# Graph layer: all 416 edge groups written to ordered places in three regions, each summed while the next is written

### Which function is being tuned?

```python
h = x @ W_in
Wij = ssp(f_ij[:, 0, :] @ W_f1 + b_f1) @ W_f2 + b_f2        # 20 -> 128 -> 128, per edge
x_ij = h[idx_j] * Wij * f_ij_cutoff                          # idx_j = dst, sorted
agg = jax.ops.segment_sum(x_ij, idx_i, num_segments=n_atoms) # idx_i = src, in no order
out = ssp(agg @ W_o1 + b_o1) @ W_o2 + b_o2
return _layernorm(x + out, axis=-1)
```

### What does the change do?

All 416 groups are written to `slots`. They form three regions (168, 132 and 116 groups), and each has its own histogram, its own first slots and its own chunks: 268, 232 and 216, 716 in all. From group 169 on each step also works two chunks, of the region before the one being written; the chunks that remain after the last group run by themselves. A block's sum is stored by a row number worked out on the chip, so that the last chunk of a block lands at the block's own place in one of three ordered arrays, and the last stage reads those with three loads a batch. The accumulating scatters, the merge, the clearing of `accum` and the loads of `src` by section are gone. `ps_w` and `ps_h` get two PSUM banks each.

```diff
-CHAINS = 3
-SORTED = 288
-CHUNKS = SORTED + REAL_BLOCKS
-CHUNKS_PER_GROUP = 3
+REGION_ENDS = (168, 300, GROUPS)
+REGIONS = len(REGION_ENDS)
+FIRST = REGION_ENDS[0]
+OUT_BLOCKS = ROWS // P
+REGION_GROUPS = [e - s for s, e in zip((0,) + REGION_ENDS, REGION_ENDS)]
+REGION_CHUNKS = [g + OUT_BLOCKS for g in REGION_GROUPS]
+CHUNKS = sum(REGION_CHUNKS)
+COUNTED = [-(-g * TILES_PER_GROUP // P) for g in REGION_GROUPS]
+CHUNKS_PER_GROUP = 2
...
+        CHUNK_STEPS = FIRST + 1 + -(-CHUNKS // CHUNKS_PER_GROUP)
+
+        def region(i, c):
+            return sum(group(i, c) >= e for e in REGION_ENDS[:-1]) if isinstance(i, int) else loop_region[0]
...
+        def over_edges(engine, step, lead, lag, with_chunks):
+            done = -lead
+            for r in range(REGIONS + 1):
+                if r < REGIONS:
+                    begin = REGION_ENDS[r - 1] if r else 0
+                    first, last = -(-(begin + lag + RING) // UNROLL), (REGION_ENDS[r] - lead) // UNROLL
+                else:
+                    if not loop_chunks[0]:
+                        break
+                    first, last = -(-(GROUPS + lag + RING) // UNROLL), CHUNK_STEPS // UNROLL
+                loop_region[0] = r
+                for c in range(done, UNROLL * first):
+                    step(0, c)
+                with engine.Fori(first, last) as i:
+                    for c in range(UNROLL):
+                        step(i, c)
+                done = UNROLL * last
+                loop_chunks[0] = with_chunks
+            for c in range(done, (CHUNK_STEPS if with_chunks else GROUPS) + lag):
                 step(0, c)
...
             def load_chunk(i, c, r):
-                if isinstance(i, int) and k == 0:
-                    for n in range(MERGED_SLOTS):
-                        sp.wait_ge(landed[n], ring_uses_in_all(n))
-                    sp.wait_ge(pad_out, 16)
+                if isinstance(i, int) and k in CHUNK_FROM:
+                    for n in range(RING):
+                        sp.wait_ge(landed[n], ring_uses_in_all(n, REGION_ENDS[CHUNK_FROM.index(k)]))
+                    sp.wait_ge(pad_out, 16 * REGIONS)
...
             def store_sum(i, c, r):
+                row = sp.value_load(sum_row[0:1, ds(k, 1)], min_val=0, max_val=SUM_ROWS - P)
                 sp.wait_ge(sum_done, k + 1)
                 sp.nop(nofuse=True)
-                sp.dma_start(block_sums[ds(k * P, P), :], sums[:, slot, :]).then_inc(sum_stored[slot], 16)
+                sp.dma_start(block_sums[ds(row, P), :], sums[:, slot, :]).then_inc(sum_stored[slot], 16)
...
             def acc_load(i, c):
-                for j in range(4):
-                    row = sp.value_load(last_row[0:1, ds(b * 4 + j, 1)], min_val=0, max_val=(CHUNKS - 1) * P)
-                    sp.dma_start(acc_in[j * 32:(j + 1) * 32, c % NODE_SLOTS, CHAINS, :],
-                                 block_sums[ds(row, P), :].rearrange("(p k) f -> p (k f)", k=4)).then_inc(
-                        acc_loaded[c % NODE_SLOTS], 16)
-                for q in range(CHAINS):
+                for q in range(REGIONS):
                     sp.dma_start(acc_in[:, c % NODE_SLOTS, q, :],
-                                 accum[q][ds(b * BATCH, BATCH), :].rearrange("(p k) f -> p (k f)", k=4)).then_inc(
-                        acc_loaded[c % NODE_SLOTS], 16)
+                                 block_sums[ds(b * BATCH + SUM_FROM[q], BATCH), :].rearrange(
+                                     "(p k) f -> p (k f)", k=4)).then_inc(acc_loaded[c % NODE_SLOTS], 16)
...
             for r in range(REGIONS):
+                pe.wait_ge(indicated, 2 * r + 2)
+                if r:
+                    pe.wait_ge(picked_done, 2 * r - 1)
+                for g in range(GROUPS_OF_EIGHT):
+                    for n in range(COUNTED[r]):
+                        last = nc.tensor.matmul(ps_c[0:BLOCKS, g // 8, g % 8 * P // 2:(g % 8 + 1) * P // 2],
...
             def edge_step(windows):
                 def step(i, c):
                     filter_in(i, c + 1)
                     add_chunk(i, c, 0)
                     filter_out(i, c)
-                    merge(i, c - 1)
                     add_chunk(i, c, 1)
                     pick_rows(i, c + 1, windows)
-                    add_chunk(i, c, 2)
                     table_step(i, c)
...
             def edge_step(i, c):
-                sum_step(i, c - 1, 2)
                 hot_step(i, c, 0)
                 rank_step(i, c + 1, 0)
                 pick_step(i, c + 2)
+                sum_step(i, c - 1, 1)
                 rank_step(i, c + 1, 1)
-                same_step(i, c)
+                msg_step(i, c)
                 hot_step(i, c, 1)
+                rank_step(i, c + 1, 2)
                 sum_step(i, c, 0)
-                msg_step(i, c)
-                rank_step(i, c + 1, 2)
-                idx_step(i, c - 1)
-                hot_step(i, c, 2)
-                sum_step(i, c, 1)
                 ssp_step(i, c + 1)
                 rank_step(i, c + 1, 3)
                 slot_step(i, c + 1)
                 table_step(i, c)
```

More of the change, by code:

```diff
@@ L46 @@
 NODE_SLOTS = 4
-CLEAR_BEFORE = 6
-ZERO_ROWS = 10
 PARTS = 3
-MERGED_SLOTS = 3
+RING = 3
 EPS = 1e-5
-SORTED = 288
-SORTED_TILES = SORTED * TILES_PER_GROUP
-SORTED_EDGES = SORTED * GROUP
+REGION_ENDS = (168, 300, GROUPS)
+REGIONS = len(REGION_ENDS)
+FIRST = REGION_ENDS[0]
 HIGH, LOW = 13, 8
 BLOCKS = HIGH * LOW
-REAL_BLOCKS = -(-ATOMS // P)
-CHUNKS = SORTED + REAL_BLOCKS
-CHUNKS_PER_GROUP = 3
+OUT_BLOCKS = ROWS // P
+REGION_GROUPS = [e - s for s, e in zip((0,) + REGION_ENDS, REGION_ENDS)]
+REGION_CHUNKS = [g + OUT_BLOCKS for g in REGION_GROUPS]
+CHUNKS = sum(REGION_CHUNKS)
+CHUNK_FROM = [sum(REGION_CHUNKS[:r]) for r in range(REGIONS)]
+SLOT_FROM = [(sum(REGION_GROUPS[:r]) + r) * GROUP for r in range(REGIONS)]
+SUM_FROM = [(sum(REGION_CHUNKS[:r]) + r * (BLOCKS + 1)) * P for r in range(REGIONS)]
+SUM_ROWS = (CHUNKS + REGIONS * (BLOCKS + 1)) * P
+COUNTED = [-(-g * TILES_PER_GROUP // P) for g in REGION_GROUPS]
+CHUNKS_PER_GROUP = 2
 SLOT_ROW = 132
@@ L64, with gnn_program @@
 assert 0 <= TILES - REAL_TILES < TILES_PER_GROUP
[L65 to L71, removed]
+assert BLOCKS * P > SPARE + P and CHUNKS_PER_GROUP * UNROLL % CHUNK_BUFS == 0
+assert UNROLL % (2 * SECTION_SLOTS) == 0 and UNROLL % RING == 0
+assert all(e % 2 == 0 for e in REGION_ENDS)
+def gnn_program(nc, x_rows, x_cols, dst_row, src_col, dst_col, cut_col, src_turned, rbf_t,
+                w_in, w_f1, b_f1, w_f2, b_f2, w_o1, b_o1, w_o2, b_o2, lane, eye, before, ramp, diag, chunk_rows, out):
     f32, bf16, i16, i32, u32 = (mybir.dt.float32, mybir.dt.bfloat16, mybir.dt.int16,
@@ L92, in gnn_program @@
         span_dram = nc.dram_tensor("span_dram", [1, SECTIONS], f32).ap()
[L93 to L96, removed]
+        counts_dram = nc.dram_tensor("counts_dram", [REGIONS, HIGH, P, LOW], f32).ap()
+        slots = nc.dram_tensor("slots", [(GROUPS + REGIONS) * GROUP, SLOT_ROW], f32).ap()
+        block_sums = nc.dram_tensor("block_sums", [SUM_ROWS, FEAT], f32).ap()
         w_in_sb = sb("w_in_sb", [P, FEAT], f32)
@@ new lines, in gnn_program @@
+        counts = sb("counts", [P, REGIONS, BLOCKS], f32)
+        next_slot = sb("next_slot", [P, REGIONS, BLOCKS], f32)
+        totals = sb("totals", [BLOCKS, REGIONS, P], f32)
+        block_i = sb("block_i", [BLOCKS, 2, REGIONS], i32)
+        block_f = sb("block_f", [BLOCKS, 3, REGIONS], f32)
+        MOST = max(COUNTED)
+        marks = MOST * P * (HIGH + LOW) // 2
+        low_bits = arena[:, marks:marks + sum(COUNTED) * P].bitcast(i32)
+        high_bits = arena[:, marks + sum(COUNTED) * P:marks + 2 * sum(COUNTED) * P].bitcast(i32)
@@ L145, in gnn_program @@
+        high16 = sb("high16", [P, sum(COUNTED) * P], bf16)
+        low16 = sb("low16", [P, sum(COUNTED) * P], bf16)
+        in_high = arena[:, 0:MOST * P * HIGH // 2].bitcast(bf16).rearrange("p (n a i) -> p n a i", a=HIGH, i=LOW)
+        in_low = arena[:, MOST * P * HIGH // 2:MOST * P * (HIGH + LOW) // 2].bitcast(bf16).rearrange(
             "p (n b j) -> p n b j", b=LOW, j=LOW)
-        picked = arena[0:BLOCKS, 0:P * LOW].rearrange("p (n j) -> p n j", j=LOW)
-        picked_sum = arena[0:BLOCKS, P * LOW:P * LOW + P]
@@ L170, in gnn_program @@
         gath_idx = sb("gath_idx", [P, 2, TILES_PER_GROUP], i32)
-        gap = sb("gap", [P, MERGED_SLOTS, TILES_PER_GROUP], f32)
-        az, ez, yz, act1, same = (arena[:, k * 2 * GROUP:(k + 1) * 2 * GROUP].rearrange("p (s e) -> p s e", s=2)
-                                  for k in range(5))
+        az, ez, yz, act1, agg_t = (arena[:, k * 2 * GROUP:(k + 1) * 2 * GROUP].rearrange("p (s e) -> p s e", s=2)
+                                   for k in range(5))
         h_cut = arena[:, 10 * GROUP:12 * GROUP].rearrange("p (s q f) -> p s q f", s=2, q=TILES_PER_GROUP)
@@ L262, in section_loads @@
             return (i * (UNROLL // 2 // SECTION_SLOTS) + (c // 2 // SECTION_SLOTS + 1)) * 16
[L265 to L280, removed]
```

(210 more changed lines are left out.)

393 lines of the change are left out of this document (151 added, 242 removed).

### What did one profiled run look like?

How to read it: one execution, slowest core, us unless ns; L and a number is a source line. 1 busy time by engine, 2 the same in 40 slices (tenths; PEclk the granted TensorE clock), 3 DMA queues, 4 the chain that set the end, 5 groups by cost and what they waited for, 6 DMA issues and landing times. The chain is left out here.

```text
span 2876.1 us, 67953 instructions
## 1 busy us (share of the span) xinstructions
PE 2020.1 (70%) x14207; PEld 1547.9 (54%) x14438; DVE 1988.2 (69%) x6665; ACT 1518.2 (53%) x3629; POOL 2060.4 (72%) x1768
## 2 busy tenths in 40 slices
PE   4567766676656666667665788888888888888454
PEld 4444444444444444444443677777777777777233
DVE  5577777777777777777777676667666666667455
ACT  2466666666666666666666444444444444443365
POOL 3277777777777777777777678878887787778332
PEclk8698899888998998998899899999999999999676
DMA  9833333333333333333333699899999999999565
GB/s 301 326 98 95 97 97 96 96 96 96 96 95 96 96 95 96 96 95 96 96 96 100 158 203 202 193 202 197 202 199 192 203 192 199 193 200 188 177 203 171
DMA packets 333492, 433.24 MB, mean 151 GB/s; under 512 B 53914, under 2 KB 196034, under 8 KB 333142
## 3 DMA queue, kind: packets, MB, share of 16 engines
q1 hardware_dynamic: 216166, 295.01, 36.8%
q0 software_dynamic: 115328, 132.33, 21.3%
q10 hardware_dynamic: 1856, 4.61, 0.5%
HBM read 258.15 MB, written 173.58 MB: 150 GB/s over the span
## 5 line engine op out<-in xcount | busy, mean ns | idle before, releaser
L586 POOL DMA_INDIRECT slots<-arena,row_idx x1152 | 1133.0, 984 | 352.8 <-issue 311.3
L609 POOL DMA_INDIRECT accum<-arena,row_idx x509 | 830.0, 1631 | 223.4 <-issue 143.0
L743 PE MATMUL ps<-h_win,y_arena 128*128 128x128 bf16 x4992 | 388.5, 234 | 331.7 <-ACT arena L932 328.8
L781 PE MATMUL ps<-arena 128*128 128x128 f32 x3088 | 447.2, 289 | 152.7 <-DVE arena L1207 150.9
L781 PEld LDWEIGHTS ps<-arena 128*128 128x128 f32 x3088 | 386.4, 197 | 278.0 <-DVE arena L1207 248.3
L743 PEld LDWEIGHTS ps<-h_win,y_arena 128*128 128x128 bf16 x4992 | 332.6, 105 | 377.6 <-DVE y_arena L1134 297.9
L755 PE MATMUL ps<-w_f_sb,arena 128*128 128x128 f32 x3328 | 466.4, 286 | 82.6 <-DVE arena L1157 68.7
L720 PE MATMUL ps<-rbf_in,w_f_sb 128*128 128x512 f32 x832 | 512.0, 701 | 9.2 <-DMA rbf_in<-rbf_t 9.2
L932 ACT ACTIVATE arena<-ps,cut_sb 128x128 f32<-128x128 f32 x1664 | 475.6, 369 | 66.1 <-PE ps L743 66.1
L755 PEld LDWEIGHTS ps<-w_f_sb,arena 128*128 128x128 f32 x3328 | 475.0, 205 | 43.0 <-issue 26.2
L1186 DVE SCALAR_TENSOR_TENSOR rank_all<-ramp_sb,hi_f,next_slot 128x104 f32<-128x104 f32 x1152 | 368.7, 320 | 30.9 <-DVE row_idx L1198 24.8
(11 more groups left out here) (130 smaller groups left out, 1767.1 us busy)
## 6 DMA issues: line engine op xcount, KB each, us to landing
arena<-slots SPq DMA_DIRECT2D x386, 264.0 KB
head_arena<-dst SPq DMA_DIRECT2D x208, 256.0 KB
block_sums<-h_arena SPq DMA_DIRECT2D x386, 64.0 KB
h_win<-h_parts SPq DMA_DIRECT2D x208, 96.0 KB
accum<-zero_rows POOLq DMA_DIRECT2D x30, 640.0 KB, 6.7
arena<-accum SPq DMA_DIRECT2D x75, 256.0 KB, 3.0
slots<-arena,row_idx POOLq DMA_INDIRECT x1152
rbf_in<-rbf_t SPq DMA_DIRECT2D x208, 84.0 KB
```

Source lines behind the costliest of these rows:

```text
L586: nc.gpsimd.indirect_dma_start(out=slots, out_offset=bass.IndirectOffsetOnAxis(ap=row_idx[:, c % MERGED_SLOTS, q:q + 1].bitcast(u32), axis=0),
L609: nc.gpsimd.indirect_dma_start(out=accum[k], out_offset=bass.IndirectOffsetOnAxis(ap=row_idx[:, c % MERGED_SLOTS, q:q + 1].bitcast(u32), a ...
L743: last = nc.tensor.matmul(ps_h[:, q * FEAT:(q + 1) * FEAT], lhs, rhs, start=(t == 0), stop=(t == PARTS - 1))
L781: last = nc.tensor.matmul(ps_c[:, turn(c, r, 2), 0:FEAT], one_hot[:, turn(c, r, ONE_HOTS), t, :], chunk[:, turn(c, r, CHUNK_BUFS), t, 0:FEAT],
```

### What were the times without the change?

| what | value |
|---|---|
| median of 3 runs | 2869.19 us (2867.76 to 2877.76) |
| profiled execution, its own time / span of its trace | 2878.01 us / 2876.1 us |
| TensorE matmul busy | 2020.1 us (70%) |
| VectorE busy | 1988.2 us (69%) |
| ScalarE busy | 1518.2 us (53%) |
| GpSimd busy | 2060.4 us (72%) |
| DMA moved | 433.24 MB, mean 151 GB/s |
| indirect writes to `slots` | 1152, first issued at 130.5 us, last at 1613.2 us |
| accumulating scatters to `accum` | 509, first issued at 1626.2 us, last at 2666.1 us |

### What was predicted before the run?

GpSimd's writes were to pace the groups written alone, VectorE the steps with two chunks, and the chain one-hot, product, sum the tail: 125 + 865 + 1560 + 300 + 150 = 3000 us, range 2880 to 3130.

### What happened to the run time?

The edit cost 14.7% of the run time.

The changed kernel takes 3293.14 us (3288.31 to 3295.24), the kernel before on the same chip 2869.42 us: a ratio of 1.1468, 95% interval 1.1441 to 1.1494. The forecast was slower, 3000 us with a range to 3130; the time lies above it. The profiled execution took 3288.31 us, its span is 3286.3 us.

What follows compares the result with a forecast made beforehand.

Steps and rivals of the forecast that it cites:

- The leftover chunks: After the last group: 220 chunks left, worked as 110 steps of two at about 2.7 us, 300 us.
- 2.7 us a pair: Leftover chunks: the chain one-hot, product, sum was to give about 2.7 us for each step of two chunks.
- Groups with two chunks: After region one: 248 steps, each a group and two chunks, 6.3 us with waits, 1560 us, covering 496 chunks.
- VectorE's 5.8 us of work: Steps of a group and two chunks: VectorE needs 3.8 + 2.0 = 5.8 us, against GpSimd's 5.1.
- about 5 us: Steps of a group and two chunks: TensorE's need per step, put at about 5 us.
- The first 168 groups, written alone: Region one, written without chunks beside it: 168 groups at 5.15 us each, 865 us.
- Preparation: Before the first group: stays near 125 us, as zeroing goes and two histograms come.
- the last stage: Node stage at the end: loses four of seven accumulator loads a batch, 150 us, from 210 us after the last scatter.
- The faster outcome: Whole kernel: VectorE almost without gaps, 5.8 us a step, 2.1 a tail step, node stage 130: about 2790 us; chance 0.16.

### Why the prediction had the direction right and the size wrong

**The main cause of the outcome.** The change ends the edge work 76 us sooner and shortens the last stage by 70 us, but it leaves 220 of 716 chunks to be worked when no group is left to hide them, and these take 557 us. Their pace is SyncE's queue: four DMAs a pair, each with a row number looked up first, 1.24 us each. With the two stores of a pair issued by ScalarE instead, the leftover chunks took 295 us and the kernel 3025.0 instead of 3293.14 us, 268 us less. Even so it was 5.6% slower than before, since 295 us still exceed the 146 us won.

**The leftover chunks: the step that failed.** The forecast was 300 us, from 2.7 us a pair for one-hot, product and sum; it measured 557 us, 5.06 us a pair. The price was taken from the busy rows of VectorE and TensorE, which give 0.75 + 1.16 + 0.34 = 2.25 us for one chunk; how two of them make 2.7 us was not worked out. The queue that issues the DMAs was not priced at all. The busy table of the profile's page does not warn of it: issuing is not counted as busy, so SyncE has no share there. That page's chain of waits did hint at it, with 9% on SyncE's queue, more than on any compute engine; and in the last stage of the kernel before, from 2660 us on, 54% of the chain lay on the look-ups and issues of the loads of the sums (L498, L499, L503). The trace of before also had the price, in its timeline (start us, length from the first to the end of the last, issues):

```profile
2006.73 1.53 SPq L449 DMA_DIRECT2D block_sums<-h_arena  x3
...
2017.07 2.97 SPq L439 DMA_DIRECT2D arena<-slots  x3
```

Three stores at a counted row start within about 1.2 us, 0.6 us apart. Three loads with a looked-up row start within about 2.6 us, 1.3 us apart. The change makes every store a looked-up one. Two loads and two such stores at 1.3 us give an estimate of 5.2 us a pair, near the 5.06 us measured.

**The 2.7 us were not the price of that chain.** With half of each product left out the kernel took 3291.0 us, against 3293.14, although a product then took about 1.19 instead of 1.67 us: TensorE's part cost nothing. With the stores issued by ScalarE a pair took 2.66 us, close to the forecast, but by the trace at the pace of SyncE's two loads, 1.32 us each. Where chunks stood ready at the end of that stage, one-hot, product and sum took 2.31 us a pair. That the forecast comes near the 2.66 us is luck.

That the moved issues shortened the stage agrees with the Trainium skill, page "Trainium Kernel Development and Optimization", section "Key Constraints": DMAs issued from several engines share the same 16 DMA engines, and what a second issuing engine saves is the sequencer's time. Here that time was the limit, 557 against 295 us.

**Groups with two chunks: the size near, the reason not shown.** The forecast for a step that writes a group and works two chunks was 6.3 us, 1560 us in all; it measured 6.47 us, 1605 us. The reason given was VectorE's 5.8 us of work with some waits. VectorE is busy 1360.9 of 1600 us there, 85%, and the chain of waits shows a loop between two engines instead, one step of it being this (start us, length us):

```profile
1504.77 0.71 DVE arena L1117
1505.48 0.04 issue
1505.53 1.16 PE ps L713 x8
1506.69 0.67 PE ps L688 x12
1507.36 0.91 PE ps L665 x2
1508.27 1.14 PE ps L713 x8
1509.41 0.05 issue
1509.46 1.07 PE ps L700 x8
1510.53 0.02 issue
1510.55 0.04 DVE arena L1085
```

VectorE makes a one-hot (L1117), TensorE works through its five jobs in program order, VectorE forms the message from the last of them (L1085), and only then comes the next one-hot in VectorE's order. That this loop sets the 6.47 us was read from the chain alone, and the same trace speaks as much for SyncE's queue. Two steps are 11 DMAs on it, and from one such round to the next it is 13.03 us, 6.5 us a step; between 1100 and 2500 us SyncE waited 8.1 us in all, always for a sum, and for sums 22.2 us in the whole execution (29 times, at most 1.7 us). The first issue of two such rounds:

```profile
1499.30 0.36 SPq L379 DMA_DIRECT2D rbf_in<-rbf_t  x1
...
1512.33 0.35 SPq L379 DMA_DIRECT2D rbf_in<-rbf_t  x1
```

So the queue is nearly full in this stage too, and a shorter loop alone may gain little. Which of the two sets the pace stays open; no run changed either here. The forecast's "about 5 us" for TensorE does not follow from the rows either: 897.38 us over 268 groups and two products of 1.16 us make 5.7 us. It measured 4.9 us, at a granted clock of 1.00 where those rows had 0.90.

**What held.** The first 168 groups, written alone, took 860 us against 865: by the chain of waits they are paced as before, by four indirect writes a group. Preparation took 124.6 us against 125, the last stage 140 us against 150. The faster outcome, which needed VectorE without gaps, did not come: VectorE is busy 227 of 556 us with the leftover chunks.

### What carries over to other kernels?

Price the queue that issues the DMAs like an engine: count its DMAs and register look-ups a step, and take the distance between their starts from a timeline where they run back to back. When work that was hidden beside another stage is left to run alone, its pace is set by whatever that stage covered, and that need not be an engine in the busy table. Splitting a reduction into regions adds partly filled chunks (716 against 386 here, for 1.44 times the edges), and those of the last region have nothing beside them.

### What did the runs show of the hardware?

TensorE's granted clock fell from 1.00 (2.4 GHz) while groups were written beside the chunks to 0.66 with the leftover chunks alone, where TensorE was busy 366 of 556 us. It was 0.51 there with half of each product left out, where 0.50 is its lower level of 1.2 GHz, and 0.99 where the stores had moved to ScalarE and TensorE was busy 247 of 295 us. The low clock cost nothing in the leftover stage of the changed kernel: with half of each product left out, at about 1.19 instead of 1.67 us for one, the kernel took 3291.0 us against 3293.14. Halving the work did not halve its time, because the clock fell with it: with the stores moved, half a product at 0.58 took 1.07 us and a whole one at 0.99 took 1.13 us. A run that leaves out matmuls to test for TensorE has to be read with its clock.

SyncE's register load of a row number took 268 ns in the median (min/median/max in ns, for the stores, from the changed kernel's trace):

```profile
L416 SPq TENSOR_LOAD <-sum_row x716: 262/268/510, 992.8 to 3145.9; - x179
```

The Trainium skill, page "DMA: Bandwidth & Descriptors", section "Latency and other measured facts", gives a floor of about 600 ns for a `tensor_load`; here the median is 268 ns, and the measurement decides. The register load is followed by 0.15 us of register operations and by gaps: with a look-up the issues lie 1.24 us apart, without one they lay 0.6 us apart in the kernel before.
